# Loading the gather's ids ahead of everything on one queue, and a top layer's weights in five loads behind the third gather

## What was changed

The load of `idx` moves from the second place on ScalarE's queue to the first on SyncE's, ahead of hot table 0. SyncE waits for `gathered[2]` (`W1_BEHIND = 2`, counted from nought: the third gathered quad, which is quad 6) before it loads the dense weights. `w1_sb` comes in four loads, one for each of the three parts and one for the tail, and `w2_sb` is the fifth; each has its own semaphore. A layer-1 block waits for its own part alone, the tail and layer 2 for theirs.

```diff
+W1_BEHIND = 2
...
-        mlp_loaded = sem("mlp_loaded")
+        w1_loaded = [sem(f"w1_loaded{part}") for part in range(len(PARTS) + 1)]
+        w2_loaded = sem("w2_loaded")
...
+            sp.dma_start(idx[:].rearrange("p c f -> p (c f)"), ids).then_inc(ids_loaded, 16)
             load_table(0)
             sp.dma_start(vocab[:], vocab_rows).then_inc(vocab_loaded, 16)
             load_table(1)
...
             sp.dma_start(ctx_sb[:], ctx_rows).then_inc(ctx_loaded, 16)
             sp.wait_ge(one_hot_used, FIRST_ONE_HOT[-1])
-            sp.dma_start(w1_sb[:], w1.rearrange("k p n -> p k n")).then_inc(mlp_loaded, 16)
-            sp.dma_start(w2_sb[:], w2.rearrange("(k p) n -> p k n", p=P)).then_inc(mlp_loaded, 16)
+            sp.wait_ge(gathered[W1_BEHIND], 16 * SLOTS * CHUNKS)
+            for part, ks in enumerate([*PARTS, TAIL]):
+                own = slice(ks[0], ks[-1] + 1)
+                sp.dma_start(w1_sb[:, own, :], w1[own].rearrange("k p n -> p k n")).then_inc(w1_loaded[part], 16)
+            sp.dma_start(w2_sb[:], w2.rearrange("(k p) n -> p k n", p=P)).then_inc(w2_loaded, 16)
             sp.wait_ge(y_saved, 1)
...
             act.dma_start(ids_sb[:], hot_ids).then_inc(hot_ids_loaded, 16)
-            act.dma_start(idx[:].rearrange("p c f -> p (c f)"), ids).then_inc(ids_loaded, 16)
             act.wait_ge(hot_ids_loaded, 16)
...
                     pe.wait_ge(z_saved, PARTS[part][-1] + 1)
-                    pe.wait_ge(mlp_loaded, 32)
+                    pe.wait_ge(w1_loaded[part], 16)
                     banks_free(("layer1", what))
...
             pe.wait_ge(z_saved, TAIL[0] + 1)
+            pe.wait_ge(w1_loaded[len(PARTS)], 16)
             for m in range(M1):
...
+                    if m == 0 and k == 0:
+                        pe.wait_ge(w2_loaded, 16)
```

## What the kernel has to compute

```python
e = jnp.stack([tbl_0[ids[:, 0]], ..., tbl_39[ids[:, 39]]], axis=1)   # 512 x 40 x 32
z = jnp.einsum('bke,kef,bkf->bk', e[:, I, :], W, e[:, J, :])          # 512 x 780, pairs i < j
h = jnp.concatenate([z, dense_ctx], axis=1)                           # 512 x 796
h = jnp.maximum(h @ W_top1 + b_top1, 0.0)                             # 512
h = jnp.maximum(h @ W_top2 + b_top2, 0.0)                             # 256
y = h @ W_top3                                                        # 512 x 1
```

## Where the time went without the edit

| | us |
|---|---|
| median of 3 runs (lowest to highest) | 190.03 (189.29 to 190.49) |
| the profiled execution, whole | 191.81 |
| its span in the profile | 190.0 |
| TensorE busy in the span | 174.8 |
| VectorE busy in the span | 148.2 |
| GpSimd busy in the span | 115.8 |
| ScalarE busy in the span | 92.0 |

### Profiler output for the unedited kernel

How to read it: one execution, slowest core, us unless ns; L and a number is a source line. 1 busy time by engine, 2 the same in 40 slices (tenths; PEclk the granted TensorE clock), 3 DMA queues, 4 the chain that set the end, 5 groups by cost and what they waited for, 6 DMA issues and landing times.

```text
span 190.0 us, 4602 instructions
## 1 busy us (share of the span) xinstructions
PE 174.8 (92%) x1976; PEld 47.3 (25%) x1976; DVE 148.2 (78%) x141; ACT 92.0 (48%) x83; POOL 115.8 (61%) x107
## 2 busy tenths in 40 slices
PE   1999949998999996999999999999999799999993
PEld 0243303321233222122122112222222122222331
DVE  0999987999999786598899898897975868882500
ACT  4877995989699520261072335252255332230421
POOL 0777777877877777778777777877068180522000
PEclk9999999999999999699999999999999999999999
DMA  5999310100000194000111000000000000000000
GB/s 187 388 410 337 106 17 10 19 10 17 16 14 16 39 352 147 17 10 10 17 14 17 11 14 16 13 14 14 3 3 0 0 3 3 0 0 3 0 3 0
DMA packets 7164, 10.80 MB, mean 57 GB/s; under 512 B 2004, under 2 KB 4696, under 8 KB 7144
## 3 DMA queue, kind: packets, MB, share of 16 engines
q1 hardware_dynamic: 3896, 8.81, 12.6%
q0 software_dynamic: 3072, 1.58, 4.8%
q10 hardware_dynamic: 176, 0.12, 0.3%
HBM read 10.50 MB, written 0.00 MB: 55 GB/s over the span
## 4 chain that ended last, share of the span: by engine, by line
PE 55%; POOL 26%; issue 8%; DMA 6%; DVE 2%; ACT 2%; ACTq 0%; DVEq 0%
POOL rows L375 26%; PE ring_ps L595 21%; PE z_ps L612 16%; PE ring_ps L621 13%; PE ring_ps L659 4%; DMA rows<-table,idx 4%; DMA idx<-ids 2%; DVE prod L314 2%; ACT copied L423 1%; PE ring_ps L580 1%; ACT h L458 0%; ACT emb L412 0%; PE ring_ps L665 0%; ACTq L436 0%; DVE y_sb L521 0%
## 5 line engine op out<-in xcount | busy, mean ns | idle before, releaser
L375 POOL DMA_INDIRECT rows<-table,idx x96 | 99.0, 1031 | 33.7 <-issue 28.9
L314 DVE TENSOR_TENSOR prod<-ring_ps,emb 128x1024 f32<-128x1024 f32 x73 | 86.8, 1220 | 16.4 <-PE ring_ps L595 15.6
L595 PE MATMUL ring_ps<-emb,wall 32*64 32x512 f32 (+1 forms) x800 | 61.2, 620 | 3.6 <-DVE prod L314 2.3
L423 ACT ACTIVATE copied<-ring_ps 128x1024 f32<-128x1024 f32 x27 | 27.6, 1025 | 57.7 <-PE ring_ps L595 54.8
L612 PE MATMUL z_ps<-prod,consts_sb 128*32 128x512 f32 x400 | 50.7, 609 | 0.1
L314 DVE TENSOR_TENSOR prod<-copied,emb 128x1024 f32<-128x1024 f32 x20 | 26.6, 1333 | 5.0 <-ACT copied L423 5.0
L314 POOL TENSOR_TENSOR prod<-copied,emb 128x1024 f32<-128x1024 f32 x7 | 16.6, 2377 | 22.5 <-ACT copied L423 22.5
L621 PE MATMUL ring_ps<-zt,w_sb 128*32 128x512 f32 x224 | 26.7, 597 | 0.0
L595 PEld LDWEIGHTS ring_ps<-emb,wall 32*64 32x64 f32 (+1 forms) x800 | 12.9, 131 | 44.3 <-issue 21.1
L399 ACT ACTIVATE distance<-ids,vocab 128x2048 f16<-128x2048 f16 x10 | 20.0, 2000 | 1.7 <-PE ring_ps L567 1.2
L402 ACT ACTIVATE one_hot<-distance,vocab 128x2048 bf16<-128x2048 f16 x10 | 20.0, 2002 | 0.3
(11 more groups left out here) (25 smaller groups left out, 56.4 us busy)
## 6 DMA issues: line engine op xcount, KB each, us to landing
w_sb<-w SPq DMA_DIRECT2D x1, 1792.0 KB, 8.0
rows<-table,idx POOLq DMA_INDIRECT x96, 2.4
table<-hot_table SPq DMA_DIRECT2D x2, 640.0 KB, 5.5
table<-hot_table SPq DMA_DIRECT2D x2, 512.0 KB, 4.1
wall<-w_pairs SPq DMA_DIRECT2D x1, 640.0 KB
wall<-w_pairs SPq DMA_DIRECT2D x1, 576.0 KB, 9.1
wall<-w_pairs SPq DMA_DIRECT2D x1, 512.0 KB, 8.1
w_sb<-w SPq DMA_DIRECT2D x1, 512.0 KB, 9.8
```

Source lines behind the costliest of these rows:

```text
L314: return eng.tensor_tensor(prod[:, o % RING_P], products, emb[:, slots:slots + 1, :].to_broadcast([P, 2, BATCH]), ALU.mult)
L375: nc.gpsimd.indirect_dma_start(rows[:, k, c, r, :], None, tables[f], bass.IndirectOffsetOnAxis(ap=idx[:, c, f:f + 1], axis=0)).then_inc(ga ...
L423: nc.scalar.activation(copied_op(o), op_banks(o), ACT.Copy).then_inc(copied_ready, 1)
L595: mm = nc.tensor.matmul(pair(("map", g), i // 2)[half, i % 2, :], wall[own, g, half], emb[own, stream, :], start=True, stop=True)
```

## Forecast, written ahead of the run

GpSimd's gather pace was taken to bound until 75 us, then mostly TensorE. Wait 1.79, ids 1.4 and clock 1.57 gave 4.76 us at quad 6, limited to 4.04 at quad 8, off the runs' median: 186.0 us, range 184.8 to 188.1.

## Timing with the edit

The edit saved 0.96% of the run time.

The changed kernel takes 188.19 us (median of 7 runs, 187.37 to 188.56), the kernel before 189.48 (7 runs, 189.29 to 190.49). The ratio is 0.9904, with a 95% interval of 0.9881 to 0.9928: about 1.8 us faster by the ratio (the two medians lie 1.3 us apart), where 4.0 had been forecast. The median lies 0.1 above the top of the range. Measured once more, the ratio was 0.9898 (0.9876 to 0.9920), with medians of 188.05 and 189.84.

What follows compares the result with a forecast made beforehand.

Steps and rivals of the forecast that it cites:

- the turn of quad 6: TensorE's turn at 75.09 us was to move by 3.19 us, 1.79 the wait and 1.4 the ids.
- the slow clock: Granted clock of 0.57 from 76 to 80 us, just after quad 6's wait; its going was to give 1.57 us.
- The wait of 1.79: TensorE's wait for gathered rows before the turn of quad 6 at 75.09 us, expected to go: 1.79 us.
- the weights' part: Dense weights loaded behind quad 6 were to remove TensorE's 1.79 us wait there and 1.57 us of the slow clock.
- The rival on the clock: The slow stretch may belong to the one profiled execution: gain 2.47 us, so 187.6; the clock's chance 0.22.
- The ids: First on SyncE's queue, they were to land in 2.65 us, at 3.39, moving all 96 gathers 1.5 us earlier.
- The slip at the front: VectorE's first work on table 0 and the hot ids' spreading were to slip up to 0.64 us, costed at nothing.
- The weights held quad 6: Dense weights held quad 6's last landing to 6.73 us, not 2.4; rival, not the cause: 188.5, chance 0.08.
- The prediction's rule against it: DMA engines take queues in turn by packet, so a bulk load hardly holds gathers; moving it gives nothing at turn 6.
- The ceiling at turn 8: The gathers' own pace was to make TensorE wait 0.7 us before quad 8, starting at 111.39; gain there 4.04 us.
- VectorE did not become the bound: Rival: without VectorE's rest in the slow stretch, TensorE may wait for it ahead of turn 8; 186.9, chance 0.07.
- The weights did not come late: Rival: weights landing after 78.6 us delay the first layer-1 block; past 84.5, 192 and more; chance 0.03.

Runs made afterwards that it cites:

- short quad 7: A cut: the last four of quad 7's sixteen gathers left out; kernel before 1.0005, weights late only 0.9930, ids first only 0.9919, both 0.9907.
- the first profile after: Profiled execution of the changed kernel, the fastest of its seven runs: 187.37 us, span 185.6 us against 190.0 before.
- the second profile after: Profile of the changed kernel, unchanged and measured again: span 187.2 us, 2.0 under the kernel before's beside it; ratio 0.9898.
- the earlier or the later kind: Executions sorted by when TensorE's short matmul times begin, over fourteen profiles: 11.1 to 13.0 us in eight, 13.9 to 14.6 in six.

## Looking back

### Why the forecast was right in direction and twice too large

**The term that was mis-sized is the turn of quad 6:** "1.79 are the wait and 1.4 the ids. With the wait I expect the slow clock to go, 1.57 more". The 1.57 us were in one execution and in none of 102 others: there they measure 0. The wait of 1.79 measures 0.59, 0.98 and 1.24 in the three other profiles. So the weights' part was costed at 3.36 us at turn 6; the pair of profiles taken side by side has 0.76 there, and the runs have nothing for it alone and 1.3 us with the short quad 7. The sum then took the gain of an execution with that stretch off the median of runs without it. The rival on the clock had the right cause and came nearer, 2.47 us for 1.8; what it kept was the full wait. The warning stood in the prediction, the profiled execution 1.78 above the median, and was given 0.22.

**The ids** were right in kind and a little low in size: they were to gain 1.5 us at the first gather and gain 2.0 in either pair of profiles. The first gather was put near 3.7 and starts at 3.21 and 3.40; the landing took 2.2 and 2.4 us where 2.65 was taken. By themselves they give 1.7 us; their 1.4 to 1.5 were the smaller part of the sum and turn out to be nearly all of the gain.

**The slip at the front** was costed at nothing because turn 2's wait covered it. In the changed kernel there is hardly a slip to cover. VectorE's first work on table 0 starts at 4.83 and 4.75, where it was at 4.54 and 4.78, but the spreading of the hot ids, which had been put among what slips, starts 0.8 us earlier (TensorE's first matmul at 3.47 and 3.67, before at 4.27 and 4.49). So TensorE now waits for the first one-hot, 0.62 us in the first profile after, and the chain there starts with the landing of hot table 0; yet its first look-up comes at 8.12 and 8.05, where it was at 8.28 and 8.51. Only with the ids alone does it come later, at 8.77 after a wait of 1.09. Of the 2.8 us of waits 1.1 are left in the second profile after, which fits the 1.8 us that the runs gained.

**The weights held quad 6:** shown. With them in front the last landing takes 5.9 to 6.7 us in the five profiles whose chain shows it, with them behind 2.4 in both profiles after. The prediction's rule against it, by the Trainium skill, "DMA: Bandwidth & Descriptors", section "Queues, rings and completion order", is that each DMA engine takes the queues with work in turn, a packet at a time. From this it forecast no gain from moving the weights, and alone they give none, but not for its reason: the landing does get shorter, and with the short quad 7 the same edit is worth 0.7%.

**The ceiling at turn 8** was rightly seen, and decides more than was said. The wait there was put at 0.7 us; it is 0.68 in the second profile after, but that the sizes agree is luck. TensorE was to be ready at 110.67 and was at 111.96; the last gather was to be issued at 108.85 and land in 2.4 us, and was issued at 109.31 and took 3.19. With the late weights alone the wait is 0.66 and takes back their whole gain. It is not met in every execution: the first profile after doesn't have it.

**The other rivals.** VectorE did not become the bound: in the profile after TensorE's maps wait for it 2.5 us in all, where it was 2.3, with 0.35 and 0.37 of it before turn 8. The weights did not come late: TensorE's waits have no entry for them.

Open stays what the late weights add once the ids are first. 0.9898 against 0.9912, and 0.9907 against 0.9919 with the cut, both lean to 0.1%, inside the intervals. Open too is how often an execution is of the earlier or the later kind, which only a profile shows, and so what the waits of the profiles measure on average. No version was found that beats the changed kernel clearly.

### What to carry to other kernels

Look at how the profiled execution stands to the median of the runs before its waits become terms of a sum; what only one execution shows (here a stretch of half clock, and the size of a wait that is 0.59 to 1.79 us in four) is a rival, not a term. When a chain passes from one engine's pace to another's, the two gains of a two-part change are not added up: both drew on the same 2.8 us of waits here. And the first small load that a long chain waits for belongs ahead of the bulk loads: 80 KB moved to the head of the queue gave 1.7 us, and on GpSimd's queue, beside the bulk loads, most of that was lost.

### What the runs showed of the hardware

- An 80 KB load takes 2.2 to 2.4 us with nothing in front of it on SyncE's queue, and 3.7 to 4.1 on ScalarE's or GpSimd's queue while SyncE's moves tables.
- The last gather of quad 6, issued behind the bulk load of the dense weights, landed after 5.9 to 6.7 us in five profiles instead of 2.4. GpSimd went on issuing meanwhile, in the profile before every 1.25 us.
- The clock of TensorE isn't tied to one wait. It fell after a wait of 1.79 us in one execution; waits of 1.7 us at turn 2 in others left it at its upper level. At the start, the short matmul times began at 11.1 to 14.6 us in fourteen profiles, though the first one-hot matmul lay at 8.05 to 8.77 in all; five matmuls from 1.19 us on did not bring them before 11.2. The granted clock of the profile was 1.00 in the stretch of long times.
- A gather's issue on GpSimd mostly takes 0.94 us, and up to 1.98 while VectorE forms the parts of a table. In the second profile after, an issue of 1.79 us and the forming of two parts lie side by side:

```profile
21.00 1.79 POOL L381 DMA_INDIRECT rows<-table,idx  x1 [0.30 <-issue]
```

```profile
20.49 1.48 DVE L471 TENSOR_TENSOR rest<-table 128x1280 f32<-128x1280 f32 x1
22.01 1.49 DVE L476 TENSOR_TENSOR third<-rest 128x1280 bf16<-128x1280 f32 x1
```

  That they hinder each other was not tested by an edit.
